# A long-convolution and mixture-of-experts layer: the first FFT of the convolution kernels in a staggered order, with two intermediate buffers

**Profiler page.** One profiled execution on the slowest core, in us unless ns is written; L12 is line 12 of the kernel. 1 busy time (PEld: TensorE's weight loads), 2 busy tenths in 40 slices (PEclk: granted clock), 3 DMA queues, 4 the chain that ended last, 5 costly groups with the idle time before them and its releaser, 6 DMA issues.

```text
span 10709.6 us, 88574 instructions; the slowest of 8 cores (10596.4 to 10709.6 us)
## 1 busy us (share of the span) xinstructions
PE 4666.9 (44%) x26752; PEld 2631.7 (25%) x26752; DVE 4287.9 (40%) x6820; ACT 2339.3 (22%) x3389; POOL 1803.1 (17%) x3112
## 2 busy tenths in 40 slices
PE   0100079664545554545545433333323325565662
PEld 0000023221222222212222211111111115454552
DVE  7244530133343333333333355555544414443443
ACT  1021023232323232323323333333321100000000
POOL 1000022222222222222222222222210000000000
PEclk9855577665767776767767655555556668787886
DMA  4501222111212121212111111111110064554558
GB/s 132 118 15 22 34 68 75 48 53 38 53 34 62 42 57 33 54 38 53 51 40 45 39 28 27 27 27 27 28 41 24 20 110 95 101 114 92 114 101 200
DMA packets 753736, 637.19 MB, mean 59 GB/s; under 512 B 241553, under 2 KB 653585, under 8 KB 752226
## 3 DMA queue, kind: packets, MB, share of 16 engines
q0 software_dynamic: 173488, 345.61, 13.0%
q1 hardware_dynamic: 475810, 259.72, 11.4%
q10 hardware_dynamic: 103968, 26.22, 1.5%
HBM read 398.38 MB, written 267.52 MB: 62 GB/s over the span
## 4 chain that ended last, share of the span: by engine, by line
PE 33%; DVE 26%; DMA 15%; ACT 10%; issue 7%; POOL 4%; another core or an unknown queue 2%; SPq 1%; DVEq 1%; ACTq 1%; POOLq 0%
PE PS L1407 10%; PE PS L1412 9%; PE PS L1593 8%; DMA p_h<-dH 6%; POOL dKLOC L963 3%; DMA dH<-p_h 2%; PE PS L539 2%; DMA dKLOC<-p_xbuf 2%; ACT L1118 2%; ACT L549 2%; PE PS L1072 1%; DMA dP<-p_at 1%; DVEq L188 1%; DVE p_h L1611 1%
## 5 line engine op out<-in xcount | busy, mean ns | idle before, releaser
L1407 PE MATMUL PS<-xnF,p_w 128*128 128x512 bf16 x4608 | 1202.9, 408 | 1111.6 <-ACT p_h L1435 1052.5
L562 DVE TENSOR_TENSOR p_tw<-p_gbuf,s_t1r 128x512 bf16<-128x512 bf16 x128 | 54.4, 425 | 2935.3 <-ACT p_gbuf L550 2935.3
L1593 PE MATMUL PS<-p_h,p_w 128*128 128x256 bf16 x8192 | 928.2, 278 | 649.0 <-DVE p_h L1617 649.0
L1412 PE MATMUL PS<-xnF,p_w 128*128 128x512 bf16 x4608 | 1163.3, 398 | 0.0
L1593 PEld LDWEIGHTS PS<-p_h,p_w 128*128 128x128 bf16 x8192 | 815.5, 100 | 761.7 <-issue 653.6
L1407 PEld LDWEIGHTS PS<-xnF,p_w 128*128 128x128 bf16 x4608 | 476.5, 104 | 1735.0 <-issue 1375.6
L963 POOL DMA_DIRECT2D dKLOC<-p_xbuf x1024 | 599.8, 768 | 1795.1 <-ACT p_xbuf L553 1780.3
L1611 DVE SCALAR_TENSOR_TENSOR p_h<-p_h,sb_be_t,p_s 128x256 bf16<-128x256 bf16 x1024 | 495.8, 484 | 920.0 <-DMA p_h<-dH 825.6
L539 PE MATMUL PS<-p_grb,s_s2wr 128*128 128x256 bf16 x256 | 74.9, 395 | 1325.9 <-DVE p_gib L567 1325.9
L1098 PE MATMUL PS<-s_i1a,p_ybuf 128*128 128x256 bf16 x512 | 207.9, 406 | 1012.5 <-DVE p_ybuf L1170 1012.5
L1432 ACT ACTIVATE p_s<-PS,sb_be_t 128x512 bf16<-128x512 f32 x512 | 351.9, 687 | 1260.9 <-DMA dH<-p_h 683.3
(11 more groups left out here) (254 smaller groups left out, 7924.2 us busy)
## 6 DMA issues: line engine op xcount, KB each, us to landing
dS<-p_s POOLq DMA_DIRECT2D x576, 128.0 KB, 2.1
dH<-p_h POOLq DMA_DIRECT2D x576, 128.0 KB, 2.3
p_s<-dS SPq DMA_DIRECT2D x256, 256.0 KB, 3.2
p_h<-dH SPq DMA_DIRECT2D x256, 256.0 KB, 3.8
p_w<-we POOLq DMA_DIRECT2D x48, 1024.0 KB, 17.8
p_x<-x SPq DMA_DIRECT2D x64, 512.0 KB, 5.9
dKLOC<-p_xbuf POOLq DMA_DIRECT2D x1024, 32.0 KB, 2.0
p_k<-dKLOC POOLq DMA_DIRECT2D x512, 64.0 KB, 2.3
```

The source lines that it names most:

```text
L1407: ins = t.matmul(b1, w1b[u % 2][:, dc * 512 + ic * 128: dc * 512 + ic * 128 + 128], cx.xnF[:, dc * L + ts * 512: dc * L + ts * 512 + 512], ...
L1412: ins = t.matmul(b3, w3b[u % 2][:, dc * 512 + ic * 128: dc * 512 + ic * 128 + 128], cx.xnF[:, dc * L + ts * 512: dc * L + ts * 512 + 512], ...
L1593: ins = t.matmul(og, wsrc[:, ic * H + dc * 128: ic * H + dc * 128 + 128], buf[:, ic * 256:ic * 256 + 256], start=False, stop=(e == 16 and ...
```

**Old kernel.**

| what | value |
|---|---|
| time, median of 3 runs | 10847.84 us (10619.74 to 10855.49) |
| the profiled execution's own time; its span | 10711.11 us; 10709.6 us |
| spans of the 8 cores; granted clock | 10596.4 to 10709.6 us; 0.682 to 0.694 |
| groups and chunks between them, from the span's start | 2020 to 5900 us |
| busy there: PE, DVE, ACT, POOL | 1965.23, 1399.53, 1139.36, 1058.61 us of 3880 |
| ACT idle for the landing of `xbuf`'s stores (L549) | 652.7 us in 96 waits |
| PE idle for the twiddled values (L539) | 1325.9 us in 128 waits |

**Computes.**

```python
xn = _layernorm(x, axis=-1)
# S4 block
vand = jnp.exp(dtA[:, :, None] * jnp.arange(Lq))
kern = 2.0 * jnp.einsum('hn,hnl->hl', coef, vand).real
k_f = jnp.fft.rfft(kern, n=2 * Lq)
u_f = jnp.fft.rfft(xn, n=2 * Lq, axis=1)
y = jnp.fft.irfft(u_f * k_f.T[None], n=2 * Lq, axis=1)[:, :Lq, :]
y = jax.nn.gelu(y + xn * D)
a, g = jnp.split(y @ W_out + b_out, 2, axis=-1)
attn = a * jax.nn.sigmoid(g)
# mixture of experts: 16 experts, 2 of them per token, and a shared one
h = jax.nn.silu(xf @ We1 + be1) * (xf @ We3 + be3)      # each expert
ffn = combine * (h @ We2 + be2) + shared_ffn(xf)
return x + attn + ffn
```

**Patch.** The batches of a group run in five steps. In step `it`, the first FFT step, the `gbuf` copies and the twiddle of batch `it` are issued beside the second FFT step, the `xbuf` copies and the stores of batch `it - 1`. `gbuf`, `grbuf` and `gibuf` become pairs; `xbuf`, the PSUM banks GB and XB and the scratch `tw1`, `tw2` stay single. ScalarE now waits for the stores of batch b-1 ahead of the `xbuf` copies of batch b, and no longer ahead of its `gbuf` copies. The small tile `ldt` moves to a scope that closes before. The number and shape of matmuls, copies, twiddle operations and stores stay the same.

```diff
-        gbuf = S2_("p2_gbuf", [128, 1024], BF16)
-        grbuf = S2_("p2_grb", [128, 512], BF16)
-        gibuf = S2_("p2_gib", [128, 512], BF16)
+        gbuf = [S2_(f"p2_gbuf{j}", [128, 1024], BF16) for j in range(2)]
+        grbuf = [S2_(f"p2_grb{j}", [128, 512], BF16) for j in range(2)]
+        gibuf = [S2_(f"p2_gib{j}", [128, 512], BF16) for j in range(2)]
...
-            for bt in range(4):
...
+            K_ = pe0g + 4
+            s1_ct = {0: K_ + 1, 1: K_ + 2, 2: K_ + 4, 3: K_ + 6}
+            s2_ct = {0: K_ + 3, 1: K_ + 5, 2: K_ + 7, 3: K_ + 8}
+            gev_end = {0: a0g + 6, 1: a0g + 8, 2: a0g + 12, 3: a0g + 16}
+            xev_end = {0: a0g + 10, 1: a0g + 14, 2: a0g + 18, 3: a0g + 20}
+            tw_cv = {b: v0 + 18 + 6 * (b + 1) for b in range(4)}
+            sgk0 = sgk.val
+            for it in range(5):
                 @block.tensor
+                def _(t, it=it):
+                    if it <= 3:
+                        t.wait_ge(ca.h, a0g + 4)
+                        if it >= 1:
+                            t.wait_ge(ca.h, gev_end[it - 1])
...
+                        ins.then_inc(ct.h, 1); ct.val += 1
+                    if it >= 1:
+                        b = it - 1
+                        t.wait_ge(cv.h, tw_cv[b])
+                        if b >= 1:
+                            t.wait_ge(ca.h, xev_end[b - 1])
...
                 @block.scalar
-                def _(s):
+                def _(s, it=it):
                     ao, aw = mkao(cx, s)
-                    if not (g_ == 0 and bt == 0):
-                        s.wait_ge(cv.h, cv.val)
-                        s.wait_ge(sgk.h, sgk.val)
-                    fftf_act(cx, s, GB, XB, gbuf, xbuf, pe0, ao, aw)
+                    if it <= 3:
+                        s.wait_ge(ct.h, s1_ct[it])
+                        if it >= 2:
+                            s.wait_ge(cv.h, tw_cv[it - 2])
+                        elif g_ > 0:
+                            s.wait_ge(cv.h, v0)
+                        aw(); ao(s.activation(gbuf[it % 2][:, 0:512], GB[0][:], AF.Copy))
+                        aw(); ao(s.activation(gbuf[it % 2][:, 512:1024], GB[1][:], AF.Copy))
+                    if it >= 1:
+                        b = it - 1
+                        s.wait_ge(ct.h, s2_ct[b])
+                        if b >= 1:
+                            s.wait_ge(sgk.h, sgk0 + 128 * b)
+                        elif g_ > 0:
+                            s.wait_ge(sgk.h, sgk0)
+                        aw(); ao(s.activation(xbuf[:, 0:512], XB[0][:], AF.Copy))
+                        aw(); ao(s.activation(xbuf[:, 512:1024], XB[1][:], AF.Copy))
                 @block.vector
+                def _(v, it=it):
                     vo, vw = mkvo(cx, v)
+                    if it <= 3:
+                        v.wait_ge(ca.h, gev_end[it])
+                        if it >= 2:
+                            v.wait_ge(ct.h, s2_ct[it - 2])
...
                 @block.gpsimd
+                def _(g, it=it):
+                    if it >= 1:
+                        b = it - 1
+                        g.wait_ge(ca.h, xev_end[b])
...
```

More of the change, by code:

```diff
@@ L585, in emit_p2 @@
         ucr = S2_("p2_ucr", [64, H]); uci = S2_("p2_uci", [64, H])
-        ldt = S2_("p2_ldt", [1, H])
         BM = {nm: S2_("p2c_" + nm, [64, 256], BF16) for nm in
@@ L613, in emit_p2 @@
                  ["dtb", "rho", "th", "r0", "r1", "r2", "r3", "r4", "r5", "r6"]}
+            ldt = SP("p2_ldt", [1, H])
             sd0 = sd.val
@@ L929, in _ @@
                     aw(); ao(s.activation(dst, pb, AF.Copy))
-            for bt in range(4):
-                pe0 = ct.val
-                a0 = ca.val
-                dve_target = cv.val + 6
-                @block.tensor
[L935 to L939, removed]
+            K_ = pe0g + 4
@@ new lines, in emit_p2 @@
+            s1_ct = {0: K_ + 1, 1: K_ + 2, 2: K_ + 4, 3: K_ + 6}
[5 more added lines that the diff above has]
+            for it in range(5):
+                @block.tensor
+                def _(t, it=it):
[3 more added lines that the diff above has]
+                            t.wait_ge(ca.h, gev_end[it - 1])
+                        ins = None
+                        for pr in range(4):
+                            og = GB[pr // 2][:, (pr % 2) * 256:(pr % 2) * 256 + 256]
+                            ins = t.matmul(og, km2[:, it * 512 + pr * 128: it * 512 + pr * 128 + 128],
+                                           cx.cst["cf"][:], start=(pr % 2 == 0), stop=(pr % 2 == 1))
+                        ins.then_inc(ct.h, 1); ct.val += 1
[5 more added lines that the diff above has]
+                        elif g_ > 0:
+                            t.wait_ge(ca.h, a0g)
+                        seq = [("s2wr", grbuf[b % 2], 0, "start"), ("s2win", gibuf[b % 2], 0, "stop"),
+                               ("s2wi", grbuf[b % 2], 1, "start"), ("s2wr", gibuf[b % 2], 1, "stop")]
+                        ins = None
+                        for cname, srcb, xbank, role in seq:
+                            for sl in range(2):
+                                ins = t.matmul(XB[xbank][:, sl * 256:sl * 256 + 256],
+                                               cx.cst[cname][:], srcb[:, sl * 256:sl * 256 + 256],
+                                               start=(role == "start" and sl == 0),
+                                               stop=(role == "stop" and sl == 1))
+                        ins.then_inc(ct.h, 1); ct.val += 1
@@ L947, in _ @@
                 @block.vector
-                def _(v):
+                def _(v, it=it):
                     vo, vw = mkvo(cx, v)
-                    if not (g_ == 0 and bt == 0):
-                        v.wait_ge(ct.h, pe0)
-                    fftf_dve(cx, v, gbuf, grbuf, gibuf, tw1, tw2, a0, vo, vw)
-                @block.gpsimd
[L954 to L964, removed]
+                    if it <= 3:
+                        v.wait_ge(ca.h, gev_end[it])
+                        if it >= 2:
+                            v.wait_ge(ct.h, s2_ct[it - 2])
+                        elif g_ > 0:
+                            v.wait_ge(ct.h, pe0g)
+                        gb = gbuf[it % 2]
+                        grv = ap(gb, 0, [(1024, 128), (256, 4), (1, 128)])
+                        giv = ap(gb, 128, [(1024, 128), (256, 4), (1, 128)])
+                        t1rb = ap(cx.cst["t1r"], 0, [(128, 128), (0, 4), (1, 128)])
+                        t1ib = ap(cx.cst["t1i"], 0, [(128, 128), (0, 4), (1, 128)])
+                        vw(); vo(v.tensor_tensor(tw1[:], grv, t1rb, ALU.mult))
+                        vw(); vo(v.tensor_tensor(tw2[:], giv, t1ib, ALU.mult))
+                        vw(); vo(v.tensor_tensor(grbuf[it % 2][:], tw1[:], tw2[:], ALU.subtract))
+                        vw(); vo(v.tensor_tensor(tw1[:], grv, t1ib, ALU.mult))
+                        vw(); vo(v.tensor_tensor(tw2[:], giv, t1rb, ALU.mult))
+                        vw(); vo(v.tensor_tensor(gibuf[it % 2][:], tw1[:], tw2[:], ALU.add))
@@ new lines, in _ @@
+                @block.gpsimd
+                def _(g, it=it):
+                    if it >= 1:
+                        b = it - 1
+                        g.wait_ge(ca.h, xev_end[b])
+                        for par in range(2):
+                            for pr in range(4):
+                                ch = g_ * 32 + b * 8 + 2 * pr + par
+                                src = ap(xbuf, par * 64 * 1024 + pr * 128,
+                                         [(1024, 64), (512, 2), (1, 128)])
+                                dst = ap(D["dKLOC"], ch * 64 * 256,
+                                         [(256, 64), (128, 2), (1, 128)])
+                                g.dma_start(out=dst, in_=src).then_inc(sgk.h, 16)
+                                sgk.val += 16
```

**Effect.** Faster: a run takes 7.4% less time than it did.

| | before | changed |
|---|---|---|
| time, median of 10 runs each | 10830.97 us (10618.55 to 10906.11) | 9935.55 us (9801.99 to 10012.58) |
| ratio of the changed kernel's time to that before, 95% interval | | 0.9262 (0.9126 to 0.9398) |
| core 4 of the profiled execution: span | 10596.4 us | 9684.8 us |
| core 4: first to last `xbuf` copy of the groups | 1955.1 to 5803.2: 3848.1 us | 1951.2 to 4918.5: 2967.3 us |

The kernel became about 7% faster.

The account below looks back on a forecast made before the run. The prediction took a group's four batches as bound by one chain's latency, with no engine full. From 10,780 us it took 920 for the groups and added 60 for the clock: about 9,920 us, range 9,730 to 10,130.

Parts of the forecast that it names:

- the ring through the single `xbuf`: In a group's batches: copy, eight issues and landing through the one `xbuf` stay as the period, 7.92 us a batch.
- The size per group: A group's fourth second FFT step ends 19.2 us after the first `xbuf` copy, not 48.0: 28.8 us earlier, 920 over 32 groups.
- the chunk or the next group follows on at once ... the last stores run under the chunk: At a group's end: following work starts directly after the fourth second FFT step, so the full 28.8 us a group is gained.
- The clock term: In chunks behind FFT stretches: shorter pauses lower the granted TensorE clock, costing 2 to 3 us on each of 24, 60 us.
- The starting point: Whole time of the kernel before, taken as 10,780 us, between the profiled time and the median.
- The feared new wait: Stores beside a chunk's weight loads land three times later, ending near 10,900 us; chance of a slower kernel 0.01.

**Why the prediction was right.**

I forecast 9,920 us and a gain of 920 us less 60; measured were 9935.55 us and a ratio of 0.9262 (0.9126 to 0.9398).

**The main cause.** In the kernel before, a batch's `gbuf` copies waited for the landing of the stores of the batch before, so that stores and compute chain lay in series: 7.92 + 8.09 = 16.01 us a batch. In the changed kernel they overlap, and the period is the longer of the two, the ring through the single `xbuf` (copy, eight issues, landing), 7.91 us in the trace. It rests on two things, each of which was tried alone. With nothing but ScalarE's wait for the stores moved from ahead of the `gbuf` copies to ahead of the `xbuf` copies, the period fell to 10.72 us and the stretch of the groups by 524.2 us. With stagger and paired buffers but the wait left ahead, the period was 10.56 us and the gain 668.9 us. With both it is 880.8 us, on a core whose clock was undisturbed. The whole time doesn't show the last 211.9 us: it was 9950.03 us with the wait left ahead and 9935.55 us with both, while the slowest core of the profiled execution was granted 0.709 and 0.685. With a pair of `xbuf` the period fell on to about 5.5 us and the stretch by another 222.4 us, which shows that the ring through the one buffer is the limit now.

**The size per group.** The prediction said that a group ends 28.8 us earlier on TensorE: 48.0 us from the first `xbuf` copy to the end of the last second step, then 19.2. Times 32 that is 920 us. Added up over core 4's 32 groups, that time fell from 1550.6 to 625.9 us, by 924.7, so this term was right. The stretch lost 880.8; what is missing arose between the groups.

**The step that was off: "the chunk or the next group follows on at once ... the last stores run under the chunk".** TensorE does start the chunk at once, but ScalarE does not come along. The fourth batch's `xbuf` copies wait for the third batch's stores, then come a table load of 1.28 us, the copies and another table load, and the chunk's third unit waits 2.09 us for its banks. Behind 24 groups that makes 50 us. In the trace, the time from the end of a group's last second step to the next group's first `xbuf` copy grew from 82.5 to 84.7 us where a chunk lies between (23 times inside the stretch, 50.6 us), and shrank from 50.0 to 48.4 us where none does (8 times, 12 us). Giving the fourth batch a buffer of its own, and changing nothing else, took these waits away (35 waits of TensorE for the chunk's banks became 8) and made the stretch 50.6 us shorter, 931.4 us below the kernel before, 11 more than the forecast 920. So the chain was counted rightly, and an engine that follows it in program order was left out: ScalarE stood 6.61 us in the fourth batch's wait, while TensorE had begun the chunk.

**The clock term was wrong in kind.** The prediction took 60 us for all cores, as if shorter pauses cost a little clock everywhere. On core 4 they cost nothing: 4488 recorded matmuls of the chunks were busy 1126.1 us after the change against 1129.0 before. The term rested on two readings of one core, 0.96 for a chunk behind a pause and 0.79 in the run of chunks without pauses. These are rows of that run in the kernel before, core 1 and then core 3 (the clock is the third number from the end):

```profile
1400.00:1940.00 540.00, 494.31 (x2240) 221.26 (x2240) 43.30 (x23) 188.90 (x290) 161.57 (x296) 0.95 0.33 88
1400.00:1940.00 540.00, 511.10 (x1962) 212.19 (x1963) 43.10 (x23) 165.76 (x254) 141.26 (x260) 0.81 0.27 75
```

Cores 2 and 3 were granted 0.81, the six others 0.95 or 0.96, at the same work without pauses; and core 3's first three chunks behind pauses were granted 0.81, 0.86 and 0.77. So it is not the pause that decides between the higher and the lower value. The lower one is found, too, in the profiled execution of the changed kernel: on core 1 the first eleven chunks of the stretch were granted 0.77 to 0.83, and eight matmuls took 2.10 us where they had taken 1.73. Its 9216 matmuls of the experts' first layer were busy 2549.0 us against 2246.7 in the kernel before, and its span is 255.4 us longer than core 4's. The kernel before has such a gap as well: in one execution (10897.72 us) cores 0 to 3 took 10833.5 to 10896.2 us and cores 4 to 7 10582.1 to 10613.7. With the pair of `xbuf`, where pauses are shorter still, all eight cores were granted 0.715 to 0.719 in the profiled execution, with spans of 9429.7 to 9521.3 us, and one die 0.699 to 0.708 in the three others. What sets the lower clock, and whether the change makes it more frequent, these runs can't tell.

**Luck in the total.** That 9935.55 us lies 16 us from the forecast is in part luck, as errors cancel. The starting point was 10,780 us, and the median before came out at 10830.97. The gain in the groups was 39 us smaller than the forecast 920. The 60 us for the clock were not there on core 4, but in each recorded execution of the changed kernel some core was granted 0.708 or less, where undisturbed cores have 0.715 to 0.721, and the time is that of the slowest core.

**The feared new wait**, stores that land three times later beside the weight loads of a chunk, which would have cost the whole gain, did not come: the landing of a store took 2.0 us at the median and 3.8 at most before, 2.1 and 3.3 after (core 4). The Trainium skill, "DMA: Bandwidth & Descriptors", section "Anatomy of one DMA — SWDGE (gpsimd) path", gives such a transfer a fixed part of about 2.0 us that is mostly the receipt of the last write; for 32 KB its fit makes 2.08 us (an estimate from that page). The trace agrees, with 2.0 to 2.1 us at the median. The chunks' stores of 128 KB, which GpSimd issues too, landed after 2.2 to 2.5 us, so four times the bytes add little. A second buffer hides the landing, as the run with the pair showed; that smaller stores would hardly shorten it was not tried.

**What to carry to other kernels.**

Before buffers are doubled, look at where the wait for a landing stands: a wait that guards `xbuf` stood ahead of copies that don't touch it, and moving this one line alone brought 524 us in the groups' stretch, where the whole change brought 881. After a loop is staggered, its period is the longest ring through one single buffer (here copy, issue, landing), and that can be added up from the timeline before. At the end of the loop, ask what each engine, which serves in the order of its program, still has to wait for before it can serve what comes next; here the last batch's wait was passed on to the work behind it, 2.1 us at a time. And a clock term should not be taken from one core: the same work was granted 0.81 on two cores and 0.95 on the others.

**What the runs showed of the hardware.**

ScalarE loads its table far more often than its functions change. All copies of the groups are `Copy`, yet each batch has a load ahead of its `gbuf` copies, and the changed kernel has 32 loads more than before, one ahead of each group's fourth `xbuf` copies. These are groups of core 4 of the changed kernel (busy, mean ns | idle before, releaser):

```profile
L976 ACT ACT_TABLE_LOAD x128 | 164.2, 1283 | 84.8 <-PE PS L947 46.4 <-DVE p_tw L1002 33.6
...
L929 ACT ACT_TABLE_LOAD x32 | 41.1, 1283 | 215.4 <-PE PS L914 213.9
L985 ACT ACT_TABLE_LOAD x32 | 41.1, 1283 | 213.5 <-DMA dKLOC<-p_xbuf 213.5
```

The third row is the new one. In this code each load stands where a new block of ScalarE's program (a function under `@block.scalar`) begins with that copy: the fifth step of a group has no `gbuf` copies, so its load falls on the `xbuf` copies, behind their wait, and its 1.28 us lie in the delay that reaches the chunk. No run changed the blocks, so that the block is the cause is argued from the code and the counts and not shown. The Trainium skill, "ScalarE: Activation LUTs", section "What ACT_TABLE_LOAD costs", gives 1283 ns for the load, as here, and about 1.38 us of drain beside it for a switch to a different set. Here the load stands between two `Copy`, and the trace shows no drain:

```profile
2506.41 0.60 ACT L986 ACTIVATE p_xbuf<-PS 128x512 bf16<-128x512 f32 x1
2507.08 1.28 ACT L976 ACT_TABLE_LOAD   x1
...
2508.38 0.60 ACT L976 ACTIVATE p_gbuf<-PS 128x512 bf16<-128x512 f32 x1
```

From the end of one copy (2507.01) to the start of the next (2508.38) are 1.37 us.

GpSimd stood for 1.6 to 2.5 us between two stores of one group, put down to issue, at five places in the 1024 stores, and at the same five stores before and after the change (core 4). This is the longest, behind the first store of a batch in the changed kernel:

```profile
2500.21 4.12 POOL L1019 DMA_DIRECT2D dKLOC<-p_xbuf  x7 [2.53 <-issue]
```

Where the stores are on the ring, that period is longer by as much: 10.45 us here, and not 7.9. The five pauses have the same lengths in both kernels, so they are no part of the difference, and no run here tells what they are.
